# Moving two "low part" subtractions from GpSimd to VectorE in a two-layer residual kernel

## The chip, the cores and the metric

The kernel runs on one core of one Trainium2 chip. The metric is the device time in microseconds of one execution, given as the median of several runs. The profile shows one execution of its own. The engines are called as the profile calls them: PE is TensorE (matmuls), PEld its weight loads, DVE is VectorE, ACT is ScalarE, POOL is GpSimd, and SP is SyncE, which here only issues transfers.

## The reference, cut to what matters

Two layers act on x, 1024 tokens of 512 values, each with a residual:

```python
# layer 0: a dense layer, and eight low-rank experts, two of them chosen per token
base   = einsum('btd,od->bto', x, W)
logits = einsum('btd,ed->bte', x, Wr) + bias_of_the_language
gates  = softmax_of_the_top_2(logits)
x = x + base + 2.0 * einsum('bter,bte,eor->bto', einsum('btd,erd->bter', x, A), gates, B)

# layer 1: the weight is made from eight integer matrices before it is used
W1 = weight + einsum('i,ijk->jk', scale * wscale, wq) + dot(scale, wzp)
b1 = bias   + einsum('i,ij->j',   scale * bscale, bq) + dot(scale, wzp)
x = x + einsum('bsi,oi->bso', x, W1) + b1
```

The matmuls have float32 inputs. Each operand is split into a high part (rounded to the type that the matmul takes) and a low part (the rest, value minus high part), and a product is three matmuls: high by high, high by low, low by high.

## The kernel before, in words

The 1024 tokens are two halves of 512 columns (h = 0, 1). The 512 rows of a contraction are four blocks of 128 (k = 0 to 3), and the 512 outputs are four blocks of 128 (o or m = 0 to 3). All tiles lie in SBUF; the sums of the matmuls lie in the eight banks of PSUM. The residual is an identity added to the weight (`ident`).

Layer 0 makes y, in eight pieces n = 4h + m. `split_y(n)` on ACT (L308 to 311) copies the piece's bank to a high part, and `y_low(n)` on DVE (L457 to 461) subtracts that from the bank: the low part. `hgT` is the transposed, gated output of the experts' first product; `split_hgT(h)` and `hgT_low(h)` (L452 to 455) split it in the same way, and PE's `lora_step(h, m)` needs both parts.

Layer 1's weight lies in the tile `w1`, two row blocks in each half of it. It is made on DVE: `add_delta(k, i)` (L408 to 415) adds wcoef[i] times the integer matrix i to row block k, 32 instructions in all, each waiting for the one before on the same row block (semaphore `dw[k]`). Before that, an identity is added to row blocks 0 and 1 on DVE (`add_identity0`) and to row blocks 2 and 3 on POOL (L279 to 284); the latter waits for the third delta of row block 2 and the first of row block 3, and DVE waits for it (`ident1_s`, L510) before it goes on with row block 3. When a row block has all eight deltas, ACT's `split_w1(k)` (L313 to 316) makes its high part. The low part `w1_lo` is a subtraction of 128x512 elements. Before the change POOL makes it for row blocks 0 and 1 (L273 to 277), and DVE for row blocks 2 and 3 (`w1_low`, L463 to 467).

No scheduler orders the work: each engine runs its own list in the order written, and semaphores join the lists. DVE's list after the routing is L494 to L522: deltas of row blocks 0 and 1, one delta of row block 2, four `y_low`, `hgT_low(1)`, three deltas, four more `y_low`, eleven deltas, `w1_low(2)`, the last delta, `w1_low(3)`, and at the end half of the last output block.

PE's list for layer 1 is L642 to L667. Row blocks 0 and 1 come first, for all outputs of half 0 (L643 to 646), then for half 1 (L647 to 653). Then it needs row block 2 for half 0, behind the wait at L654, row block 3 for half 0, behind the wait at L657, and row blocks 2 and 3 for half 1. Its waits on W1's low parts are those at L644 (row blocks 0 and 1), L654 and L657. As each output block is done, ACT adds b1 to it and SP stores it; the last half block is done by DVE (L521).

Of the kernel before, what the change touches and what calls it, by code (L numbers as in the profile page):

```python
# [8 lines left out]
D = 512  # L9
# [24 lines left out]
def cond_resid_kernel(nc, x0k0_t, w0k0_t, x1k0_t, xw_t, x1_t, agbe_t, w1_t, wq_t, small_t, out_t):  # L34
    fp32 = mybir.dt.float32
# [4 lines left out]
    ALU = mybir.AluOpType  # L40
# [4 lines left out]
    with ctx:  # L45
        def sb(name, shape, dt=fp32):
            return ctx.enter_context(nc.sbuf_tensor(name, shape, dt))

        def sem(name):
            return ctx.enter_context(nc.semaphore(name))  # L50
# [16 lines left out]
        w1 = sb("w1", [P, PAIRS, PD])  # L67
        w1_hi = sb("w1_hi", [P, PAIRS, PD], f32r)
        w1_lo = sb("w1_lo", [P, PAIRS, PD], f32r)
# [68 lines left out]
        w1_hi_s = sem("w1_hi_s")  # L138
# [15 lines left out]
        hgT_lo_s = sem("hgT_lo_s")  # L154
        y_lo = sem("y_lo")
        dw = [sem(f"dw{k}") for k in range(KC)]
        w1_lo1_s = sem("w1_lo1_s")
        last_out_s = sem("last_out_s")
        dve_step = sem("dve_step")

# [7 lines left out]
        b1_s = sem("b1_s")  # L168
        ident1_s = sem("ident1_s")
        pool_step = sem("pool_step")  # L170
        w1_lo0_s = sem("w1_lo0_s")


        tile_mm = sem("tile_mm")
# [11 lines left out]
        def w0_of(k):  # L186
            return xw[:, k, 0 if k else 1, :]
# [6 lines left out]
        @block.sync  # L194
        def _(sp):
            def load_wq(j):
                if j >= WQ_SLOTS:

                    for k in range(2):
                        sp.wait_ge(dw[k], 2 * (j - WQ_SLOTS + 1))  # L200
                if j == 0:

                    for i in range(2):
                        sp.dma_start(wq[:, 0, i, :], wq_t[0, :, i, :]).then_inc(wq_first_in[i], 16)
                    return
                sp.dma_start(wq[:, j % WQ_SLOTS, :, :], wq_t[j]).then_inc(wq_in[j], 16)


            sp.dma_start(xwf[:, 0:FIRST], x0k0_t).then_inc(x0k0_in, 16)  # L209
            sp.dma_start(xwf[:, FIRST:AG + 2 * D], w0k0_t).then_inc(w0k0_in, 16)  # L210
            sp.dma_start(x1[:, 0, :], x1k0_t).then_inc(x1k0_in, 16)
            for k in range(1, KC):
                sp.dma_start(xw[:, k, :, :], xw_t[k - 1]).then_inc(xw_in[k], 16)
            sp.dma_start(agbe[:, :], agbe_t).then_inc(agbe_in, 16)
            sp.dma_start(small[:, :], small_t).then_inc(small_in, 16)
            sp.dma_start(x1[:, 1, :], x1_t[:, 0:D]).then_inc(x1_in[0], 16)
            sp.dma_start(x1[:, 2:KC, :], x1_t[:, D:]).then_inc(x1_in[1], 16)
            for q in range(PAIRS):
                sp.dma_start(w1[:, q, :], w1_t[q]).then_inc(w1_in[q], 16)
                for j in range(q * QUADS, (q + 1) * QUADS):  # L220
                    load_wq(j)
            for n, (h, o, c) in enumerate(OUT_PIECES):
                if n < len(OUT_PIECES) - 1:
                    sp.wait_ge(out_s, n + 1)
                else:
                    sp.wait_ge(last_out_s, 1)
                sp.dma_start(out_t[h, o, :, c], xw[:, o, h, c]).then_inc(out_stored, 16)
            sp.wait_ge(out_stored, 16 * len(OUT_PIECES))

        @block.gpsimd  # L230
        def _(pool):
            steps = [0]

            def link(ins):

                steps[0] += 1
                ins.then_inc(pool_step, 1)
                pool.wait_ge(pool_step, steps[0])

            def constants():  # L240
                pool.wait_ge(small_in, 16)
                nc.gpsimd.tensor_tensor(wcoef[:, :], scale, wscale, ALU.mult).then_inc(wcoef_s, 1)
                nc.gpsimd.tensor_tensor(bcoef[:, :], scale, bscale, ALU.mult)
                pool.wait_ge(sif_s, 1)
                link(nc.gpsimd.tensor_tensor(slen[:, :], scale, sif[:, NW:2 * NW], ALU.mult))
                n = NW // 2
                while n:
                    ins = nc.gpsimd.tensor_tensor(slen[:, 0:n], slen[:, 0:n], slen[:, n:2 * n], ALU.add)
                    link(ins) if n > 1 else ins.then_inc(shift_s, 1)
                    n //= 2  # L250
                link(nc.gpsimd.tensor_tensor(bprod[:, :, :], bcoef[:, :].unsqueeze(1).to_broadcast([P, KC, NW]),
                                             sif[:, 2 * NW:].rearrange("p (k i) -> p k i", k=KC), ALU.mult))
                n = NW // 2
                while n:
                    link(nc.gpsimd.tensor_tensor(bprod[:, :, 0:n], bprod[:, :, 0:n], bprod[:, :, n:2 * n], ALU.add))
                    n //= 2
                link(nc.gpsimd.tensor_tensor(bsum[:, :], bprod[:, :, 0:1].rearrange("p k i -> p (k i)"), bias_o, ALU.add))
                nc.gpsimd.tensor_tensor(b1[:, :], bsum[:, :], shift.to_broadcast([P, KC]), ALU.add).then_inc(b1_s, 1)

            nc.gpsimd.memset(ident[:, :], 0.0).then_inc(ident0, 1)  # L260
            nc.gpsimd.iota(lane[:, :, :], pattern=[[0, TOP_K], [1, E]], base=0, channel_multiplier=0,
                           allow_small_or_imprecise_dtypes=True).then_inc(lane_s, 1)
            pool.wait_ge(ident0, 1)
            nc.gpsimd.affine_select(out=ident[:, :], in_=ident[:, :], compare_op=ALU.not_equal, fill=1.0,
                                    base=0, pattern=[[-1, P]], channel_multiplier=1).then_inc(ident_s, 1)
            pool.wait_ge(ident_s, 1)
            for k in range(1, KC):
                pool.wait_ge(xw_in[k], 16)
                dg = w0_of(k)[:, k * P:(k + 1) * P]
                nc.gpsimd.tensor_tensor(dg, dg, ident[:, :], ALU.add).then_inc(w0_diag, 1)  # L270
            pool.wait_ge(lane_s, 1)
            constants()
            for k in range(2):  # L273
                c = slice(k * D, (k + 1) * D)
                pool.wait_ge(w1_hi_s, k + 1)
                nc.gpsimd.tensor_tensor(w1_lo[:, 0, c], w1[:, 0, c], w1_hi[:, 0, c].bitcast(fp32),  # L276
                                        ALU.subtract).then_inc(w1_lo0_s, 1)

            pool.wait_ge(dw[2], 3)  # L279
            pool.wait_ge(dw[3], 1)  # L280
            for k in range(2, KC):
                c = (k % 2) * D + k * P
                nc.gpsimd.tensor_tensor(w1[:, 1, c:c + P], w1[:, 1, c:c + P], ident[:, :],
                                        ALU.add).then_inc(ident1_s, 1)
# [86 lines left out]
        def _(dve):  # L371
# [36 lines left out]
            def add_delta(k, i):  # L408
                q, j = k // 2, (k // 2) * QUADS + i // 2
                c = slice((k % 2) * D, (k % 2 + 1) * D)  # L410
                dve.wait_ge(wq_in[j] if j else wq_first_in[i], 16)
                if i:
                    dve.wait_ge(dw[k], i)
                nc.vector.scalar_tensor_tensor(w1[:, q, c], wq[:, j % WQ_SLOTS, i % 2, c], wcoef[:, i:i + 1],  # L414
                                               w1[:, q, c], ALU.mult, ALU.add).then_inc(dw[k], 1)
# [36 lines left out]
            def hgT_low(h):  # L452
                dve.wait_ge(hgT_hi_s, h + 1)
                nc.vector.tensor_tensor(hgT_lo[:, h, :], bank[T_BANK][:, :], hgT_hi[:, h, :].bitcast(fp32),
                                        ALU.subtract).then_inc(hgT_lo_s, 1)
# [7 lines left out]
            def w1_low(k):  # L463
                q, c = k // 2, slice((k % 2) * D, (k % 2 + 1) * D)
                dve.wait_ge(w1_hi_s, k + 1)
                nc.vector.tensor_tensor(w1_lo[:, q, c], w1[:, q, c], w1_hi[:, q, c].bitcast(fp32),
                                        ALU.subtract).then_inc(w1_lo1_s, 1)

            dve.wait_ge(w0k0_in, 16)
            nc.vector.tensor_copy(w0_hi[:, 0, P:D], w0_of(0)[:, P:D]).then_inc(w0_first_hi, 1)  # L470
# [31 lines left out]
            for n in range(KC):  # L502
                y_low(n)
            hgT_low(1)
            add_delta(2, 1)
            add_delta(3, 0)
            add_delta(2, 2)
# [10 lines left out]
            h, o, c = OUT_PIECES[-1]  # L518
# [6 lines left out]
        def _(pe):  # L525
# [115 lines left out]

            pe.wait_ge(y_lo, KC)  # L642
            for k in range(2):  # L643
                pe.wait_ge(w1_lo0_s, k + 1)  # L644
                for o in range(KC):
                    l1_step(L1_BANK[0][o], 0, o, k)
            for o in range(KC - 1):  # L647
# [3 lines left out]
            pe.wait_ge(y_lo, 2 * KC)  # L651
            for k in range(2):
                l1_step(LAST_BANK[0], 1, KC - 1, k, OUT_PIECES[LAST_PIECE][2])
            pe.wait_ge(w1_lo1_s, 1)  # L654
            for o in range(KC):
                l1_step(L1_BANK[0][o], 0, o, 2)
            pe.wait_ge(w1_lo1_s, 2)  # L657
            for o in range(KC):
                l1_step(L1_BANK[0][o], 0, o, 3).then_inc(l1_mm, 1)
            for o in range(KC - 1):  # L660
# [62 lines left out]
```

## Time and profile before

| what | value |
|---|---|
| median of 3 runs | 67.6 us (67.01 to 68.47) |
| profiled execution: its own time | 67.1 us |
| profiled execution: its span, first to last instruction | 65.3 us |
| PE busy | 61.7 us, 95% of the span |
| PEld busy | 51.3 us, 79% |
| DVE busy | 44.6 us, 68% |
| ACT busy | 25.7 us, 39% |
| POOL busy | 11.1 us, 17% |

A busy time is the sum over the engine's instructions, whose records may overlap a little. The span is shorter than the execution's own time by 1.8 us, which lie before the first and behind the last instruction. A row of a timeline gives the start in us from the span's start, the time from the first start to the last end, the engine, the line, the operation with its output and inputs, and how many instructions are merged in the row. Names are shortened: `w` is `w1`, `wq` the integer matrices, `w_hi` and `w_lo` W1's parts (or W0's, by line), `act_hi` and `act_lo` the parts of x or y.

### The profile page before, as it was taken

The numbers are of one execution on the slowest core, as the hardware profiler recorded it, in microseconds if no ns is written. First come the engines' busy times: TensorE is split into PE (matmuls) and PEld (weight loads), VectorE is DVE, ScalarE is ACT, GpSimd is POOL, SyncE is SP. The second block draws the span as 40 slices with busy tenths as digits, with TensorE's granted clock in tenths as the row PEclk, the third lists the DMA queues.
The fourth block names the chain that finished last, engine by engine and source line by source line (L and its number), as shares of the span: only waits on it lengthen the run. The fifth ranks groups of instructions, "written<-read, shape, count | busy, mean of one in ns | idle before, by whom it ended". The sixth has DMA issues, their size and how long they took to land.

```text
span 65.3 us, 891 instructions
## 1 busy us (share of the span) xinstructions
PE 61.7 (95%) x306; PEld 51.3 (79%) x306; DVE 44.6 (68%) x97; ACT 25.7 (39%) x46; POOL 11.1 (17%) x26
## 2 busy tenths in 40 slices
PE   5999999999999999999999999999999999999930
PEld 2279888889999888888888888888888888888920
DVE  0029899997979499999999999999999400000020
ACT  5446459876113210810099238200011306944700
POOL 5000352798400000000029305000000000000000
PEclk9999999999999999999999999999999999999999
DMA  0899999999999999999991000000000000794462
GB/s 0 230 351 310 371 407 402 426 399 444 426 431 421 421 404 439 426 426 416 437 421 65 0 0 10 0 0 0 0 0 0 0 0 0 266 375 162 163 238 80
DMA packets 4323, 15.30 MB, mean 234 GB/s; under 512 B 608, under 2 KB 992, under 8 KB 3424
## 3 DMA queue, kind: packets, MB, share of 16 engines
q1 hardware_dynamic: 4320, 15.26, 59.6%
q8 instruction: 2, 0.03, 0.2%
q14 instruction: 1, 0.01, 0.0%
HBM read 13.16 MB, written 2.10 MB: 234 GB/s over the span
## 4 chain that ended last, share of the span: by engine, by line
PE 89%; DMA 5%; DVE 1%; SPq 1%; issue 0%; DVEq 0%
PE bank L529 21%; PE bank L527 21%; PE bank L528 21%; PE bank L550 12%; DMA xwf<-w0k_t 5%; PE bank L584 4%; PE bank L592 4%; PE bank L588 4%; PE bank L563 1%; DVE xwf L521 1%; SPq L209 1%; DVEq L520 0%
## 5 line engine op out<-in xcount | busy, mean ns | idle before, releaser
L414 DVE SCALAR_TENSOR_TENSOR w<-wq,wcoef,w 128x512 f32<-128x512 int32 x32 | 21.8, 746 | 0.4 <-DMA wq<-wq_t 0.3
L527 PE MATMUL bank<-act_hi,w_hi 128*128 128x512 f32 (+1 forms) x56 | 21.2, 379 | 0.0
L529 PE MATMUL bank<-act_hi,w_lo 128*128 128x512 f32 (+1 forms) x56 | 21.0, 375 | 0.0
L528 PE MATMUL bank<-act_lo,w_hi 128*128 128x512 f32 (+1 forms) x56 | 20.9, 374 | 0.0
L529 PEld LDWEIGHTS bank<-act_hi,w_lo 128*128 128x128 f32 x56 | 10.5, 188 | 1.9
L528 PEld LDWEIGHTS bank<-act_lo,w_hi 128*128 128x128 f32 x56 | 10.6, 188 | 1.8
L527 PEld LDWEIGHTS bank<-act_hi,w_hi 128*128 128x128 f32 x56 | 10.6, 188 | 1.8
L521 DVE TENSOR_SCALAR xwf<-bank,b 128x256 f32<-128x256 f32 x1 | 0.5, 484 | 10.6 <-PE bank L529 10.6
L311 ACT CAST act_hi<-bank 128x512 fp32r<-128x512 f32 x8 | 4.6, 593 | 7.4 <-PE bank L529 7.2
L367 ACT ACTIVATE xwf<-bank,b 128x512 f32<-128x512 f32 (+1 forms) x8 | 5.2, 663 | 5.1 <-PE bank L529 5.1
L315 ACT CAST w_hi<-w 128x512 fp32r<-128x512 f32 x4 | 2.5, 623 | 8.8 <-DVE w L414 8.8
L276 POOL TENSOR_TENSOR w_lo<-w,w_hi 128x512 fp32r<-128x512 f32 x2 | 2.6, 1342 | 16.7 <-ACT w_hi L315 16.7
L460 DVE TENSOR_TENSOR act_lo<-bank,act_hi 128x512 fp32r<-128x512 f32 x8 | 5.3, 687 | 0.1
L584 PE MATMUL bank<-act_hi,w_hi 128*128 128x512 f32 x12 | 3.5, 415 | 0.0
L470 DVE CAST w_hi<-xwf 128x384 fp32r<-128x384 f32 x1 | 0.4, 360 | 4.6 <-DMA xwf<-w0k_t 4.6
L572 PE MATMUL bank<-const-bfloat16-1.0 128*128 128x512 bf16 x6 | 2.7, 626 | 0.8 <-PEq L712 0.8
L301 ACT COPY hx<-bank 128x408 f32<-128x408 f32 (+1 forms) x3 | 1.4, 462 | 5.2 <-PE bank L550 5.2
L550 PE MATMUL bank<-agbe,x 128*128 128x136 f32 x24 | 3.4, 279 | 0.0
L295 ACT ACTIVATE w<-w,slen 128x1024 f32<-128x1024 f32 x2 | 2.3, 1153 | 2.5 <-DMA w<-w_t 2.4
L592 PE MATMUL bank<-act_hi,w_lo 128*128 128x512 f32 x12 | 3.2, 390 | 0.0
L588 PE MATMUL bank<-act_lo,w_hi 128*128 128x512 f32 x12 | 3.2, 390 | 0.0
L529 PE MATMUL bank<-hgT_hi,be_lo 128*128 128x512 f32 x8 | 3.1, 390 | 0.0
(67 smaller groups left out, 74.8 us busy)
## 6 DMA issues: line engine op xcount, KB each, us to landing
wq<-wq_t SPq DMA_DIRECT2D x7, 1024.0 KB, 14.5
out_t<-xwf SPq DMA_DIRECT2D x7, 256.0 KB, 2.1
xwf<-xw_t SPq DMA_DIRECT2D x3, 512.0 KB, 6.3
w<-w_t SPq DMA_DIRECT2D x2, 512.0 KB, 12.8
wq<-wq_t SPq DMA_DIRECT2D x2, 512.0 KB, 9.5
x<-x_t SPq DMA_DIRECT2D x1, 512.0 KB, 8.1
agbe<-agbe_t SPq DMA_DIRECT2D x1, 460.0 KB, 7.8
xwf<-w0k_t SPq DMA_DIRECT2D x1, 384.0 KB, 3.4
```

Of the source, the lines that this page charges most:

```text
L311: nc.scalar.copy(act_hi[:, Y_SLOT[h], m, :], bank[L0_BANK[h][m]][:, :]).then_inc(y_hi, 1)
L367: nc.scalar.activation(xw[:, o, h, c], bank[b][:, 0:c.stop - c.start], ACT.Identity, bias=b1[:, o:o + 1]).then_inc(out_s, 1)
L414: nc.vector.scalar_tensor_tensor(w1[:, q, c], wq[:, j % WQ_SLOTS, i % 2, c], wcoef[:, i:i + 1], w1[:, q, c], ALU.mult, ALU.add).then_inc(d ...
L460: nc.vector.tensor_tensor(act_lo[:, Y_SLOT[h], m, :], bank[L0_BANK[h][m]][:, :], act_hi[:, Y_SLOT[h], m, :].bitcast(fp32), ALU.subtract).t ...
L527: nc.tensor.matmul(dst, w_hi, a_hi, start=first, stop=False)
L528: nc.tensor.matmul(dst, w_hi, a_lo, start=False, stop=False)
L529: return nc.tensor.matmul(dst, w_lo, a_hi, start=False, stop=last)
L550: return nc.tensor.matmul(bank[H_GROUP_BANK[g]][:, (n - a) * AG:(n - a + 1) * AG], x_of(h, k)[:, c:c + P], ag_of(k), start=k == 0 and n == ...
L572: nc.tensor.matmul(bank[T_BANK][:, :], ones[:, 0:P], ones, start=True, stop=True)
L584: nc.tensor.matmul(bank[L0_BANK[0][m]][:, :], w0_hi[:, k, m * P:(m + 1) * P], act_hi[:, 0, k, :], start=k == 0, stop=False)
L588: nc.tensor.matmul(bank[L0_BANK[0][m]][:, :], w0_hi[:, k, m * P:(m + 1) * P], act_lo[:, 0, k, :], start=False, stop=False)
L592: nc.tensor.matmul(bank[L0_BANK[0][m]][:, :], w0_lo[:, k, m * P:(m + 1) * P], act_hi[:, 0, k, :], start=False, stop=False)
```

## The change

The two subtractions of row blocks 0 and 1 leave POOL's list and stand on DVE's, right behind `hgT_low(1)` and ahead of the three deltas. The two semaphores on W1's low parts become one, which counts all four in the order in which DVE makes them; PE's waits name the same four parts at the same places.

```diff
-        w1_lo1_s = sem("w1_lo1_s")
+        w1_lo_s = sem("w1_lo_s")
...
-        w1_lo0_s = sem("w1_lo0_s")
...
             constants()
-            for k in range(2):
-                c = slice(k * D, (k + 1) * D)
-                pool.wait_ge(w1_hi_s, k + 1)
-                nc.gpsimd.tensor_tensor(w1_lo[:, 0, c], w1[:, 0, c], w1_hi[:, 0, c].bitcast(fp32),
-                                        ALU.subtract).then_inc(w1_lo0_s, 1)
...
                 dve.wait_ge(w1_hi_s, k + 1)
                 nc.vector.tensor_tensor(w1_lo[:, q, c], w1[:, q, c], w1_hi[:, q, c].bitcast(fp32),
-                                        ALU.subtract).then_inc(w1_lo1_s, 1)
+                                        ALU.subtract).then_inc(w1_lo_s, 1)
...
             hgT_low(1)
+            w1_low(0)
+            w1_low(1)
             add_delta(2, 1)
...
             for k in range(2):
-                pe.wait_ge(w1_lo0_s, k + 1)
+                pe.wait_ge(w1_lo_s, k + 1)
...
-            pe.wait_ge(w1_lo1_s, 1)
+            pe.wait_ge(w1_lo_s, 3)
...
-            pe.wait_ge(w1_lo1_s, 2)
+            pe.wait_ge(w1_lo_s, 4)
```

DVE's list around the second `hgT_low`, before the change (L460 is `y_low`, L454 `hgT_low`, L414 `add_delta`, L466 `w1_low`):

```order
31 L460 TENSOR_TENSOR act_lo<-bank,act_hi 128x512 x4
32 L454 TENSOR_TENSOR hgT_lo<-bank,hgT_hi 128x512
33 L414 SCALAR_TENSOR_TENSOR w<-wq,wcoef,w 128x512 x3
34 L460 TENSOR_TENSOR act_lo<-bank,act_hi 128x512 x4
35 L414 SCALAR_TENSOR_TENSOR w<-wq,wcoef,w 128x512 x11
36 L466 TENSOR_TENSOR w_lo<-w,w_hi 128x512
37 L414 SCALAR_TENSOR_TENSOR w<-wq,wcoef,w 128x512
38 L466 TENSOR_TENSOR w_lo<-w,w_hi 128x512
```

The same place of the changed kernel, whose lines are six lower (L454 is `y_low`, L448 `hgT_low`, L408 `add_delta`, L460 `w1_low`):

```order
31 L454 TENSOR_TENSOR act_lo<-bank,act_hi 128x512 x4
32 L448 TENSOR_TENSOR hgT_lo<-bank,hgT_hi 128x512
33 L460 TENSOR_TENSOR w_lo<-w,w_hi 128x512 x2
34 L408 SCALAR_TENSOR_TENSOR w<-wq,wcoef,w 128x512 x3
35 L454 TENSOR_TENSOR act_lo<-bank,act_hi 128x512 x4
36 L408 SCALAR_TENSOR_TENSOR w<-wq,wcoef,w 128x512 x11
37 L460 TENSOR_TENSOR w_lo<-w,w_hi 128x512
38 L408 SCALAR_TENSOR_TENSOR w<-wq,wcoef,w 128x512
39 L460 TENSOR_TENSOR w_lo<-w,w_hi 128x512
```

Row 33 is new, and all that stood behind `hgT_low` stands two instructions later. On POOL, the end of the list before the change (L258 is the last of b1, L276 the two subtractions, L283 the identities of row blocks 2 and 3):

```order
21 L257 TENSOR_TENSOR bsum<-bprod,small 128x4
22 L258 TENSOR_TENSOR b<-bsum,slen 128x4
23 L276 TENSOR_TENSOR w_lo<-w,w_hi 128x512 x2
24 L283 TENSOR_TENSOR w<-w,ident 128x128 x2
25 L45 UNCONDITIONAL_BRANCH
```

and of the changed kernel:

```order
21 L256 TENSOR_TENSOR bsum<-bprod,small 128x4
22 L257 TENSOR_TENSOR b<-bsum,slen 128x4
23 L277 TENSOR_TENSOR w<-w,ident 128x128 x2
24 L45 UNCONDITIONAL_BRANCH
```

The two subtractions are gone, and the identities follow b1 directly. The lists of PE, ACT and SP hold the same instructions in the same order.

## Rows read from the trace of the kernel before

**Rows 1.** The page: busy time, and two lines of the 40 slices.

```profile
PE 61.7 (95%) x306; PEld 51.3 (79%) x306; DVE 44.6 (68%) x97; ACT 25.7 (39%) x46; POOL 11.1 (17%) x26
...
DVE  0029899997979499999999999999999400000020
...
PEclk9999999999999999999999999999999999999999
```

**Rows 2.** Waits: who waited for what, us in total, times, longest us.

```profile
PE bank L572 <- PEq L712: 0.8, 1, 0.8
...
DVE w_lo L466 <- ACT w_hi L315: 0.7, 1, 0.7
```

**Rows 3.** Chain that ended last, from 49 us: start us, us, what.

```profile
50.91 0.23 PE bank L527
...
62.49 0.13 PE bank L529
62.72 0.48 DVE xwf L521
```

**Rows 4.** Timeline of the weight loads, behind the waits at L644, L648, L654 and L657.

```profile
40.29 0.19 PEld L527 LDWEIGHTS bank<-act_hi,w_hi 128*128 128x128 f32 x1
...
43.01 0.19 PEld L527 LDWEIGHTS bank<-act_hi,w_hi 128*128 128x128 f32 x1
...
45.73 0.19 PEld L527 LDWEIGHTS bank<-act_hi,w_hi 128*128 128x128 f32 x1
...
50.51 0.19 PEld L529 LDWEIGHTS bank<-act_hi,w_lo 128*128 128x128 f32 x1
50.63 0.19 PEld L527 LDWEIGHTS bank<-act_hi,w_hi 128*128 128x128 f32 x1
...
53.27 0.19 PEld L527 LDWEIGHTS bank<-act_hi,w_hi 128*128 128x128 f32 x1
```

**Rows 5.** Timeline of DVE, from the last deltas of row blocks 0 and 1.

```profile
29.42 4.72 DVE L414 SCALAR_TENSOR_TENSOR w<-wq,wcoef,w 128x512 f32<-128x512 int32 x7
34.06 2.60 DVE L460 TENSOR_TENSOR act_lo<-bank,act_hi 128x512 fp32r<-128x512 f32 x4
36.58 0.68 DVE L454 TENSOR_TENSOR hgT_lo<-bank,hgT_hi 128x512 fp32r<-128x512 f32 x1
37.17 2.07 DVE L414 SCALAR_TENSOR_TENSOR w<-wq,wcoef,w 128x512 f32<-128x512 int32 x3
39.30 2.73 DVE L460 TENSOR_TENSOR act_lo<-bank,act_hi 128x512 fp32r<-128x512 f32 x4
41.95 7.37 DVE L414 SCALAR_TENSOR_TENSOR w<-wq,wcoef,w 128x512 f32<-128x512 int32 x11
49.34 0.69 DVE L466 TENSOR_TENSOR w_lo<-w,w_hi 128x512 fp32r<-128x512 f32 x1
49.95 0.75 DVE L414 SCALAR_TENSOR_TENSOR w<-wq,wcoef,w 128x512 f32<-128x512 int32 x1
51.38 0.69 DVE L466 TENSOR_TENSOR w_lo<-w,w_hi 128x512 fp32r<-128x512 f32 x1 [0.69 <-ACT w_hi L315]
62.72 0.48 DVE L521 TENSOR_SCALAR xwf<-bank,b 128x256 f32<-128x256 f32 x1 [10.65 <-PE bank L529]
```

**Rows 6.** Timeline of ACT: parts of W1 and of y.

```profile
34.22 0.63 ACT L315 CAST w_hi<-w 128x512 fp32r<-128x512 f32 x1
...
38.68 2.63 ACT L311 CAST act_hi<-bank 128x512 fp32r<-128x512 f32 x4 [2.36 <-PE bank L529]
48.69 0.62 ACT L315 CAST w_hi<-w 128x512 fp32r<-128x512 f32 x1 [7.38 <-DVE w L414]
50.73 0.62 ACT L315 CAST w_hi<-w 128x512 fp32r<-128x512 f32 x1 [1.42 <-DVE w L414]
```

**Rows 7.** Timeline of POOL: its last four instructions.

```profile
33.92 2.64 POOL L276 TENSOR_TENSOR w_lo<-w,w_hi 128x512 fp32r<-128x512 f32 x2 [16.70 <-ACT w_hi L315]
39.33 0.89 POOL L283 TENSOR_TENSOR w<-w,ident 128x128 f32<-128x128 f32 x2 [2.76 <-DVE w L414]
```

**Rows 8.** Timeline of PE: the last matmul.

```profile
62.33 0.28 PE L529 MATMUL bank<-act_hi,w_lo 128*128 128x256 f32 x1
```

**Rows 9.** Timeline of the weight loads at the start: warm-up, then the first weights.

```profile
1.58 0.15 PEld L572 LDWEIGHTS bank<-const-bfloat16-1.0 128*128 128x128 bf16 x1 [0.28 <-issue]
2.01 0.15 PEld L572 LDWEIGHTS bank<-const-bfloat16-1.0 128*128 128x128 bf16 x1 [0.28 <-issue]
...
3.19 0.95 PEld L550 LDWEIGHTS bank<-xwf 128*128 128x128 f32 x4 [0.61 <-DMA xwf<-x0k_t]
4.57 0.95 PEld L550 LDWEIGHTS bank<-xwf 128*128 128x128 f32 x4 [0.43 <-DMA xwf<-w0k_t]
```

## The prediction

> **What bounds the kernel now.** I read the busy times and the slices first. PE is busy for 61.7 of 65.3 us, and DVE's slices stand at 9 or more from about 23 us until about 50 us [rows 1]: PE is full, and one other engine is nearly full while PE runs. The waits come next. PE's matmuls waited once, for 0.8 us before the first one, and were never again idle; DVE's only wait in the second half, before the last output, is 0.7 us for W1's last high part [rows 2]. The chain that ended last says the same from the other end: an unbroken run of matmuls, then DVE's half block, then a store [rows 3]. So the end is set by PE's list. A microsecond saved on POOL or DVE is worth nothing; a microsecond added on DVE costs what it makes PE wait, and no more.
>
> The question is therefore one of margins: for each wait of PE on W1's low parts, when the weights behind it are due and when DVE hands them over. The first weights of row blocks 0, 1, 2 and 3 are loaded at 40.29, 43.01, 50.63 and 53.27 [rows 4]. Before, POOL had finished both low parts of row blocks 0 and 1 at 33.92 + 2.64 = 36.56 [rows 7], and DVE those of row blocks 2 and 3 at 49.34 + 0.69 = 50.03 and 51.38 + 0.69 = 52.07 [rows 5]. The margins were 3.7, 6.5, **0.60** and 1.20 us. The third is the thin one.
>
> **The change part by part.** *What leaves POOL*: 2.64 us of an engine that sat idle from its b1 until 33.92 and again for 2.76 us ahead of its identities [rows 7]. Nothing waited for it for long, so this is worth 0. The identities start when DVE has done the three deltas behind `hgT_low(1)`, as before (37.17 + 2.07 = 39.24 to 39.33, a hand-over of 0.09).
>
> *What DVE gets*: two subtractions of 128x512 from SBUF, the shape of L466. One lasts 0.69, but what follows starts earlier: L466 at 49.34, the next instruction at 49.95, so 0.61 of DVE's time each; `hgT_low`, the nearest other shape, takes 0.59 (36.58 to 37.17) [rows 5]. Two of them are 1.22, between 1.18 and, if neither overlaps its successor, 1.38. I take 1.22, the same operation on the same tiles. They wait for nothing: the second high part was done at 34.22 + 0.63 = 34.85 [rows 6], long before 37.17.
>
> The Trainium skill has a rule that would make them dearer: "VectorE: DVE Perf Modes", section "The DRAIN you can't avoid", says that the next Vector instruction does not start until the pipe is empty, and adds that one which is not held starts earlier. By its first half each costs its full duration, 1.38 for two and 0.16 more in the sum below; the rows above, with 0.61 between starts of a 0.69 instruction, go by the second half.
>
> *Who is queued behind them on DVE*, in order. (a) Three deltas, at (34.06 - 29.42) / 7 = 0.663 each. (b) The second four `y_low`. Here DVE had some air. The third delta started at 37.17 + 2 x 0.663 = 38.50 and left DVE free at 39.16; `y_low` began at 39.30, held by ACT's first cast of that group, which starts at 38.68. The four then took 41.95 - 39.30 = 2.65, paced by ACT, whose last cast ended at 38.68 + 2.63 = 41.31 [rows 6]; the first four, not held, took 36.58 - 34.06 = 2.52 [rows 5]. So 0.14 + 0.13 = 0.27 of the 1.22 is absorbed: the group would begin at 39.16 + 1.22 = 40.38 and end with ACT ahead of it all the time. (c) The identities on POOL would run from about 40.55 to 41.44, while DVE wants them only at 41.95 + 0.95 = 42.90: 1.4 us of cover. (d) Eleven deltas and `w1_low(2)`, back to back before, now later by 1.22 - 0.27 = 0.95. Their low part is done at 50.03 + 0.95 = 50.98.
>
> *What PE sees.* Row block 0 is ready at about 37.86 (37.17 + 0.69) for 40.29, row block 1 at 38.47 for 43.01: no wait, 2.4 us of cover at the least. The pieces of y of half 1 are 0.95 later, the second of them near 41.7 (40.38 + 0.63 + 0.69) against a first load of half 1 at 45.73 [rows 4]: no wait. Row block 2 is the late one: 50.98, and a hand-over. No row shows one from DVE to PE. From DVE to ACT it is 0.03 (49.95 + 0.75 = 50.70 to 50.73) [rows 5, 6]; the longest is 0.11, from PE to DVE (62.33 + 0.28 = 62.61 to 62.72) [rows 5, 8]. I take 0.03, since it is also a release by DVE. The load that stood at 50.63 starts at 51.01: PE waits **0.38**. Row block 3 is ready at 52.07 + 0.95 = 53.02 for a load at 53.27 + 0.38 = 53.65: no second wait. PE has no gap in which to win back the 0.38, so all of what follows, the stores too, moves by it.
>
> *The sum*: 0 for POOL, 0 for row blocks 0, 1 and 3, +0.38 for row block 2. The bounds of that term: 0.34 with the cheaper instruction; 0.54 with no overlap between the two; 0.62 if nothing of the 1.22 is absorbed, and 0.70 with the long hand-over as well. Below zero is excluded, because PE's list is unchanged and had no gap to lose. The profiled execution took 67.1 us (span 65.3, and 1.8 around it) and would take 67.48. It lies 0.5 under the median of the runs, 67.6, so the forecast for a median is 67.6 + 0.38 = **67.98**, say 68.0.
>
> **The rivals.**
> 1. *The wait stays hidden.* If DVE has 0.4 us more air than I found, or the order of the profile's records near 50.6 us is off by that much, PE's load at 50.63 doesn't move: 67.6. For it: the margin was 0.60, and the shift of 0.95 is only a third of a microsecond over it. Against it: DVE had no other wait from 28 us on, except the one for W1's last high part [rows 2], which comes too late. Chance 0.13.
> 2. *The clock falls.* The only gap in PE's work, at 50.63, makes PE's clock fall to its lower level, and the tail, which is pure matmuls, runs at it. For it: the warm-up's 512-column matmuls stand 0.43 apart (2.01 - 1.58) [rows 9], against 0.23 for those of the chain [rows 3], so there is a slower pace and an engine that has just begun shows it. Against it: the two gaps in the weight loads at the start, 0.61 and 0.43 [rows 9], are as long as the one I expect or longer, and the granted clock reads 9 tenths or more, the level of 2.4 GHz, in every slice, these included [rows 1]. Its price is 0.43 - 0.23 = 0.20 for each such matmul; it decides (2% is 1.35 us, of which 0.38 are there already) from 5 of them on. With fifteen, 3.0 + 0.38: 71.0. Chance 0.04. The Trainium skill, "TensorE: Matmul & The Clock Gate", Part 1, states that the slow clock is the default and that activity releases it; no row here shows it fall back.
> 3. *POOL's absence speeds DVE.* Both engines read SBUF, and with POOL's 2.64 us gone DVE's work beside it could go faster and give back the 1.22. Against it: the four `y_low` beside POOL took 0.63 each, `hgT_low` right behind POOL's end 0.59, and the seven deltas before it 0.663 against (49.34 - 41.95) / 11 = 0.67 with POOL idle [rows 5, 7]. Nothing was slowed. It would give 67.6. Chance 0.03.
>
> That PE might wait for row blocks 0 or 1 is covered by 2.4 us above.
>
> **How the numbers follow.** Forecast 0.80, rivals 0.13, 0.04 and 0.03. The range takes in the hidden wait and the forecast's upper bound of 0.70, with some scatter of a median of such runs (single runs lay between 67.01 and 68.47): 67.6 - 0.3 = 67.3 to 67.6 + 0.70 + 0.3 = 68.6. Only the clock case lies outside, and a rest for scatter. About 2%, 1.35 us, is what a measurement of this kernel tells from no change. The forecast and rivals 1 and 3 lie within it: 0.94. Slower by more: the clock, 0.04. Faster by more has no mechanism: 0.02 for scatter alone.
>
> **What would show it.** In the changed kernel's profile: no row of POOL for `w_lo`; two more rows of DVE behind `hgT_low`, 0.61 apart; the next four `y_low` at a pace of 0.63 from about 40.4; `w1_low` of row block 2 ending near 51.0; one gap in the weight loads of 0.3 to 0.5 us there, released by DVE, with the first load of row block 2 near 51.0; none before row block 3; and the last matmul at 62.7. I'd be wrong if the load stays at 50.63 (rival 1), if matmuls behind the gap stand 0.43 apart (rival 2), or if the deltas behind the two new instructions come less than 0.8 or more than 1.3 us later than before.

## The result, and the profile after

The changed kernel takes **67.47 us** (median of 20 runs, 67.07 to 69.39), the kernel before, run with it, 67.09 (20 runs). The ratio is **1.0064**, 95% interval 1.0040 to 1.0087: a small loss, well under 2%, whose interval leaves out 1. A ratio leaves out, of each kernel, the runs more than 1.5% above that kernel's own fastest: two of twenty on either side here, but in the last group of runs below 11 of the 35 of the kernel before and at most 3 of the 12 of each other kernel, which raises the ratios there. The profiled execution took 67.27 us with a span of 65.5. The page answers to [rows 1]:

```profile
PE 61.9 (95%) x306; PEld 51.3 (78%) x306; DVE 45.4 (69%) x99; ACT 25.7 (39%) x46; POOL 8.3 (13%) x24
...
DVE  0029999997977399999999999999999520000020
...
PEclk9999999999999999999999999999999999999999
```

POOL lost 2.8 us of busy time and two instructions, DVE gained 0.8 and two. PE's busy time hardly moved: a gap of a few tenths in 65 us doesn't show on a page. It shows in the waits of the weight loads, which have a fourth row (us in total, times, longest):

```profile
PEld bank L568 <- issue: 1.8, 5, 0.7
PEld bank L546 <- DMA xwf<-x0k_t: 0.6, 1, 0.6
PEld bank L546 <- DMA xwf<-w0k_t: 0.4, 1, 0.4
PEld bank L523 <- DVE w_lo L460: 0.2, 1, 0.2
```

L523 is the first matmul of a product of three, L460 is `w1_low`. The timeline of the weight loads puts the wait where [rows 4] had the load at 50.63:

```profile
40.16 0.19 PEld L523 LDWEIGHTS bank<-act_hi,w_hi 128*128 128x128 f32 x1
...
50.26 0.19 PEld L524 LDWEIGHTS bank<-act_lo,w_hi 128*128 128x128 f32 x1
50.38 0.19 PEld L525 LDWEIGHTS bank<-act_hi,w_lo 128*128 128x128 f32 x1
50.80 0.19 PEld L523 LDWEIGHTS bank<-act_hi,w_hi 128*128 128x128 f32 x1 [0.23 <-DVE w_lo L460]
...
53.45 0.19 PEld L523 LDWEIGHTS bank<-act_hi,w_hi 128*128 128x128 f32 x1
```

Loads of these half-width steps stand 0.12 apart, so the next was due at 50.50 and came at 50.80: PE was held for **0.30 us**. (The row counts 0.23 of idle time, because it counts from the end of the load before.) Row block 3's load, at 53.45, has no wait. On the matmuls the 0.30 comes in two parts. Before, the first matmul of row block 2 stood 0.12 behind its predecessor, and its successor 0.23 behind it:

```profile
50.63 0.28 PE L529 MATMUL bank<-act_hi,w_lo 128*128 128x256 f32 x1
50.75 0.40 PE L527 MATMUL bank<-act_hi,w_hi 128*128 128x512 f32 x1
50.98 0.40 PE L528 MATMUL bank<-act_lo,w_hi 128*128 128x512 f32 x1
```

After, it comes 0.30 behind its predecessor, 0.18 late, and its successor 0.34 behind it, 0.11 more:

```profile
50.50 0.28 PE L525 MATMUL bank<-act_hi,w_lo 128*128 128x256 f32 x1
50.80 0.50 PE L523 MATMUL bank<-act_hi,w_hi 128*128 128x512 f32 x1
51.14 0.40 PE L524 MATMUL bank<-act_lo,w_hi 128*128 128x512 f32 x1
51.37 0.40 PE L525 MATMUL bank<-act_hi,w_lo 128*128 128x512 f32 x1
```

DVE's timeline, against [rows 5], says why:

```profile
33.94 2.62 DVE L454 TENSOR_TENSOR act_lo<-bank,act_hi 128x512 fp32r<-128x512 f32 x4
36.48 0.68 DVE L448 TENSOR_TENSOR hgT_lo<-bank,hgT_hi 128x512 fp32r<-128x512 f32 x1
37.08 1.28 DVE L460 TENSOR_TENSOR w_lo<-w,w_hi 128x512 fp32r<-128x512 f32 x2
38.28 2.07 DVE L408 SCALAR_TENSOR_TENSOR w<-wq,wcoef,w 128x512 f32<-128x512 int32 x3
40.27 2.48 DVE L454 TENSOR_TENSOR act_lo<-bank,act_hi 128x512 fp32r<-128x512 f32 x4
42.66 7.37 DVE L408 SCALAR_TENSOR_TENSOR w<-wq,wcoef,w 128x512 f32<-128x512 int32 x11
50.06 0.69 DVE L460 TENSOR_TENSOR w_lo<-w,w_hi 128x512 fp32r<-128x512 f32 x1
```

The low part of row block 2 is done at 50.06 + 0.69 = 50.75, and PE's load follows at 50.80, a hand-over of 0.05. On POOL, against [rows 7], only the identities are left:

```profile
40.43 0.88 POOL L277 TENSOR_TENSOR w<-w,ident 128x128 f32<-128x128 f32 x2 [24.00 <-DVE w L408]
```

**How to compare two executions to a few hundredths.** Starts on the span's clock move by some tenths from one execution to the next before layer 1 begins (its first load is at 40.29 before and at 40.16 after). I therefore use the stretch of layer 1, from its first weight load to the start of its last matmul. Before it is 62.33 - 40.29 = 22.04 [rows 4, 8]; after, with the row below, 62.51 - 40.16 = 22.35: 0.31 longer, which is the gap and nothing else.

```profile
62.51 0.28 PE L525 MATMUL bank<-act_hi,w_lo 128*128 128x256 f32 x1
```

Two profiled executions below (the changed kernel's third, and the one with four subtractions) came into layer 1 later than the others, from a delay in layer 0; of them, too, only the stretch is used.

### The profile page after: what moved, and what is told of

The parts are those of the page before. It is cut to its first block, busy times and chain, and to the rows that moved or that the text cites. A ratio compares the mean times of both kernels' runs of the same rounds, so it can differ in the third digit from the quotient of the medians.

```text
span 65.5 us, 891 instructions
## 1 busy us (share of the span) xinstructions
PE 61.9 (95%) x306; PEld 51.3 (78%) x306; DVE 45.4 (69%) x99; ACT 25.7 (39%) x46; POOL 8.3 (13%) x24
## 4 chain that ended last, share of the span: by engine, by line
PE 89%; DMA 5%; DVE 1%; SPq 1%; issue 0%; DVEq 0%
PE bank L523 21%; PE bank L525 21%; PE bank L524 21%; PE bank L546 12%; DMA xwf<-w0k_t 5%; PE bank L580 4%; PE bank L588 4%; PE bank L584 4%; PE bank L559 1%; DVE xwf L517 1%; SPq L208 1%; DVEq L516 0%
## 5 line engine op out<-in xcount | busy, mean ns | idle before, releaser
L408 DVE SCALAR_TENSOR_TENSOR w<-wq,wcoef,w 128x512 f32<-128x512 int32 x32 | 21.8, 747 | 0.4 <-DMA wq<-wq_t 0.4
L523 PE MATMUL bank<-act_hi,w_hi 128*128 128x512 f32 (+1 forms) x56 | 21.4, 381 | 0.0
L525 PE MATMUL bank<-act_hi,w_lo 128*128 128x512 f32 (+1 forms) x56 | 21.0, 375 | 0.0
L523 PEld LDWEIGHTS bank<-act_hi,w_hi 128*128 128x128 f32 x56 | 10.5, 188 | 2.0 <-DVE w_lo L460 0.2
L525 PEld LDWEIGHTS bank<-act_hi,w_lo 128*128 128x128 f32 x56 | 10.5, 188 | 2.0
L454 DVE TENSOR_TENSOR act_lo<-bank,act_hi 128x512 fp32r<-128x512 f32 x8 | 5.0, 684 | 0.1
L277 POOL TENSOR_TENSOR w<-w,ident 128x128 f32<-128x128 f32 x2 | 0.9, 462 | 24.0 <-DVE w L408 24.0
L464 DVE CAST w_hi<-xwf 128x384 fp32r<-128x384 f32 x1 | 0.4, 360 | 4.5 <-DMA xwf<-w0k_t 4.5
L380 DVE TENSOR_TENSOR w_lo<-xwf,w_hi 128x512 fp32r<-128x512 f32 x4 | 3.3, 820 | 0.0
```

The lines of the kernel that those rows point to most:

```text
L380: nc.vector.tensor_tensor(w0_lo[:, k, :], w0_of(k), w0_hi[:, k, :].bitcast(fp32), ALU.subtract).then_inc(w0_lo_s, 1)
L454: nc.vector.tensor_tensor(act_lo[:, Y_SLOT[h], m, :], bank[L0_BANK[h][m]][:, :], act_hi[:, Y_SLOT[h], m, :].bitcast(fp32), ALU.subtract).t ...
L523: nc.tensor.matmul(dst, w_hi, a_hi, start=first, stop=False)
L525: return nc.tensor.matmul(dst, w_lo, a_hi, start=False, stop=last)
```

## The experiments

The theory is **late hand-over**: two more instructions on DVE make row block 2's low part late for PE, and every cost is that wait. The rivals: a **fixed cost** in proportion to what stands on DVE, wherever it stands, and **POOL's absence**, something that an emptier list of POOL changes. Ratios are to the kernel before in the same group of runs; all edits are against the changed kernel.

**The changed kernel again.**

> The changed kernel once more, as the control of this group. Late hand-over (PE waits for the low part of row block 2): one gap of 0.3 us in the weight loads near 50.5 us, released by DVE's subtraction, ratio to the kernel before 1.004 to 1.007. Rival 'fixed cost' (the changed lists or the merged semaphore cost something each time, wherever they stand): the same ratio; this run does not tell them apart, it sets the level for the other three.

Ratio 1.0068 (1.0034 to 1.0102). The gap: due at 50.50 + 0.12 = 50.62, came at 50.88, 0.26 late, and the stretch is 62.58 - 40.28 = 22.30.

**Half of the change.**

```diff
             constants()
+            pool.wait_ge(w1_hi_s, 1)
+            nc.gpsimd.tensor_tensor(w1_lo[:, 0, 0:D], w1[:, 0, 0:D], w1_hi[:, 0, 0:D].bitcast(fp32),
+                                    ALU.subtract).then_inc(w1_lo0_s, 1)
...
             hgT_low(1)
-            w1_low(0)
             w1_low(1)
...
```

(Left out are the semaphore `w1_lo0_s`, and PE's waits, which name it for row block 0 and count one less for the others.)

> Only row block 1's low part is made on DVE, row block 0's stays on POOL. Late hand-over: DVE gets 0.60 us more, of which 0.40 goes into the air of the second group of y_low, so row block 2's low part comes 0.2 us later than before, inside the margin of 0.6: no gap in the weight loads, ratio 1.000 (0.998 to 1.002). Rival 'fixed cost', in proportion to what was moved: half of the loss, ratio 1.003. Rival 'POOL's absence': also about half.

Ratio 1.0017 (0.9983 to 1.0051), whose interval holds both expectations, so the trace decides. DVE's part for row block 2, and PE's loads around its due time (here L464 is `w1_low`, L526 to L528 the three matmuls):

```profile
49.23 0.69 DVE L464 TENSOR_TENSOR w_lo<-w,w_hi 128x512 fp32r<-128x512 f32 x1
```
```profile
50.19 0.19 PEld L528 LDWEIGHTS bank<-act_hi,w_lo 128*128 128x128 f32 x1
50.31 0.19 PEld L526 LDWEIGHTS bank<-act_hi,w_hi 128*128 128x128 f32 x1
```

The low part is done at 49.92, 0.39 ahead of the load, which stands in its place. From layer 1's first load (39.97) `w1_low` of row block 2 starts 9.26 later; before it was 49.34 - 40.29 = 9.05, after 50.06 - 40.16 = 9.90. So the first subtraction costs 0.21 and the second 0.64: the first goes largely into DVE's air. The stretch is 62.00 - 39.97 = 22.03: half of the work moved, none of the cost. In layer 1 a fixed cost is out.

**All of the change, with row block 2 finished one delta earlier.**

```diff
-            for i in range(1, NW - 2):
+            for i in range(1, NW - 3):
                 add_delta(3, i)
                 add_delta(2, i + 2)
-            add_delta(3, NW - 2)
+            add_delta(2, NW - 1)
+            add_delta(3, NW - 3)
             w1_low(2)
+            add_delta(3, NW - 2)
             add_delta(3, NW - 1)
```

> All of the change, but DVE's last deltas in another order: row block 2's last delta stands one place earlier, and its low part with it. Late hand-over: row block 2's low part ends near 50.2 us, before PE's load at 50.5 asks for it; two deltas of one row block in a row cost DVE some 0.1 us each, so row block 3's low part ends near 53.0, just ahead of 53.15: no gap, ratio 1.000 (0.998 to 1.002), 0.3 to 0.4 us under the changed kernel. Rivals 'fixed cost' and 'POOL's absence': still 1.006, since the same instructions stand on the same engines.

Ratio 1.0003 (0.9962 to 1.0044). The timeline of DVE's end of the list, and of PE's load (L460 is `w1_low`, L525 the first matmul of three):

```profile
49.29 0.69 DVE L460 TENSOR_TENSOR w_lo<-w,w_hi 128x512 fp32r<-128x512 f32 x1
49.90 1.60 DVE L408 SCALAR_TENSOR_TENSOR w<-wq,wcoef,w 128x512 f32<-128x512 int32 x2
52.19 0.69 DVE L460 TENSOR_TENSOR w_lo<-w,w_hi 128x512 fp32r<-128x512 f32 x1 [0.69 <-ACT w_hi L309]
```
```profile
50.20 0.19 PEld L525 LDWEIGHTS bank<-act_hi,w_hi 128*128 128x128 f32 x1
...
52.93 0.19 PEld L525 LDWEIGHTS bank<-act_hi,w_hi 128*128 128x128 f32 x1
```

Row block 2 is done at 49.98 for a load at 50.20, row block 3 at 52.88 for one at 52.93. That load was due at 50.20 + (53.27 - 50.63) = 52.84 [rows 4], so it came 0.09 late, and still the stretch is 61.92 - 39.86 = 22.06. The load runs ahead of its matmul, which starts at 53.07: 0.14 behind the load, where before it was 0.23 (53.27 to 53.50):

```profile
53.07 0.40 PE L525 MATMUL bank<-act_hi,w_hi 128*128 128x512 f32 x1
```
```profile
53.50 0.39 PE L527 MATMUL bank<-act_hi,w_hi 128*128 128x512 f32 x1
```

The price of two deltas of one row block in a row shows too: 1.60 for the two at 49.90, against 1.41 for two that take turns, as in the kernel before:

```profile
37.17 1.41 DVE L414 SCALAR_TENSOR_TENSOR w<-wq,wcoef,w 128x512 f32<-128x512 int32 x2
```

All instructions of the change are here, on the same engines, with nothing lost on PE. In layer 1 that takes away both rivals.

**POOL keeps its work too**, into a tile that nobody reads.

```diff
             constants()
+            for k in range(2):
+                c = slice(k * D, (k + 1) * D)
+                pool.wait_ge(w1_hi_s, k + 1)
+                nc.gpsimd.tensor_tensor(spare[:, c], w1[:, 0, c], w1_hi[:, 0, c].bitcast(fp32), ALU.subtract)
...
```

(Left out, here and below, is the declaration of `spare`.)

> All of the change, and POOL makes the two subtractions as well, at its old place, into a spare tile that nobody reads. Late hand-over: the same gap of 0.3 us, ratio 1.006 (1.003 to 1.009); the DVE instructions beside POOL take no longer. Rival 'POOL's absence' (something in POOL's list going empty moved the time): back to 1.000. If POOL's reads of SBUF hold up DVE, the ratio goes over 1.010.

Ratio 1.0103 (1.0062 to 1.0143): over what was expected. But the trace is the changed kernel's: the load due at 50.26 came at 50.56, a gap of 0.30, and the stretch is 62.25 - 39.92 = 22.33. So it was run again:

> The run with POOL's two subtractions kept beside DVE's, once more, because its ratio of 1.010 with few runs lay over the changed kernel's 1.006 to 1.007 while its trace showed the same gap of 0.30 us. Late hand-over: 1.006 (1.003 to 1.009). If POOL's work costs something of its own, again 1.010.

Ratio 1.0011 (0.9970 to 1.0052), stretch 62.44 - 40.07 = 22.37. One kernel, two intervals that don't touch: the scatter between groups, which ran on different chips, is larger than the intervals say. A third time, below, gave 1.0049. The three agree in the trace alone. In the first of the three, POOL's two subtractions took 2.60 beside DVE's `y_low`, and the first group of those took 2.62 for four:

```profile
33.70 2.62 DVE L459 TENSOR_TENSOR act_lo<-bank,act_hi 128x512 fp32r<-128x512 f32 x4
```
```profile
33.59 2.60 POOL L276 TENSOR_TENSOR spare<-w,w_hi 128x512 fp32r<-128x512 f32 x2 [16.02 <-ACT w_hi L314]
```

With POOL idle in the changed kernel it was 2.62 as well. In layer 1's stretch, 22.33, 22.37 and 22.34 with POOL's work and 22.30 to 22.35 without, POOL neither helps nor hurts.

**More of the dose: three subtractions on DVE, then four.** The extra ones go into a spare tile.

```diff
             w1_low(1)
+            for k in range(1):     # 2 for four subtractions
+                c = slice(k * D, (k + 1) * D)
+                nc.vector.tensor_tensor(spare[:, c], w1[:, 0, c], w1_hi[:, 0, c].bitcast(fp32), ALU.subtract)
```

> The change, and one more subtraction of the same shape on DVE behind the two, into a spare tile that nobody reads: three in all. The air of the second y_low group (0.40 us) is used up, so every further 0.60 us on DVE should hold PE up by 0.60. Late hand-over: gap of 0.90 us in the weight loads (0.30 + 0.60), released by DVE's subtraction for row block 2, none ahead of row block 3; ratio to before 1.0135 to 1.016. Rival 'fixed cost', in proportion to the instructions on DVE (1.5 times 0.65%): 1.010.

> The change, and two more subtractions on DVE into the spare tile: four in all. Late hand-over: gap of 1.50 us (0.30 + 1.20), ratio 1.0225 to 1.025. Rival 'fixed cost' (twice 0.65%): 1.013. If the gap made PE's clock fall, the matmuls behind it would stand 0.43 apart instead of 0.23, and the ratio would be 1.05 or more.

Three: ratio 1.0143 (1.0088 to 1.0197), stretch 62.89 - 39.95 = 22.94. Four: 1.0192 (1.0142 to 1.0243), stretch 65.28 - 41.71 = 23.57. The ratio of four lies under the expected 1.0225, which its interval still holds; its stretch is what the expected gap of 1.50 asks for. The weight loads of three, then PE's matmuls of four (L527 to L529 are the three matmuls):

```profile
50.17 0.19 PEld L529 LDWEIGHTS bank<-act_hi,w_lo 128*128 128x128 f32 x1
51.16 0.19 PEld L527 LDWEIGHTS bank<-act_hi,w_hi 128*128 128x128 f32 x1 [0.80 <-DVE w_lo L461]
```

(The second was due at 50.17 + 0.12 = 50.29: 0.87 late.)

```profile
53.56 0.50 PE L527 MATMUL bank<-act_hi,w_hi 128*128 128x512 f32 x1 [1.23 <-DVE w_lo L461]
53.90 0.40 PE L528 MATMUL bank<-act_lo,w_hi 128*128 128x512 f32 x1
54.14 0.40 PE L529 MATMUL bank<-act_hi,w_lo 128*128 128x512 f32 x1
```

| subtractions of row blocks 0 and 1 on DVE | stretch, us | over before, us |
|---|---|---|
| none (before) | 22.04 | 0 |
| one | 22.03 | -0.01 |
| two (the change) | 22.35 | 0.31 |
| three | 22.94 | 0.90 |
| four | 23.57 | 1.53 |

Nothing up to a threshold between one and two, then about 0.6 for each, which is what one takes of DVE's time. That is the shape of a margin that is used up, not of a fixed cost. The margin can be added up: 0.40 of DVE's air (worked out below), and the 0.60 of the prediction less a hand-over of 0.05, make 0.95 us, between the 0.60 of one subtraction and the 1.20 of two. Behind the longest gap the matmuls are 0.34 and then 0.24 apart, not 0.43, and the granted clock stays at 1.00, its upper level:

```profile
52.00:54.00 2.00, 0.77 (x5) 1.00 0.00 0
54.00:58.00 4.00, 4.00 (x19) 1.00 0.00 0
```

(stretch and its length, PE's busy time, number of matmuls, granted clock, and DMA's share and rate.)

**What a comparison of this kernel tells.** Because of the spread above, a last group had the kernel before against itself, and three others with it.

> The kernel before, unchanged, against itself: what the comparison shows where nothing differs. Every theory expects 1.000; how far the ratio stands from it says how small a difference this measurement tells. The run with POOL's subtractions kept gave 1.010 and then 1.001 for one kernel, so I expect up to 0.5% either way.

> The changed kernel again, in the group of the unchanged one and of the one with POOL's subtractions. Late hand-over: gap of 0.30 us in the trace, ratio 1.004 to 1.007 over the unchanged kernel, give or take the scatter that the unchanged kernel shows.

> POOL's two subtractions kept beside DVE's, third time, in one group with the changed kernel. Late hand-over: the changed kernel's ratio, and in the trace 22.3 us from layer 1's first weight load to its last matmul, as there. If POOL's work costs something: 0.4% over the changed kernel; if it gives something: under it by as much.

> The change with row block 2's last delta one place earlier, again. Late hand-over: no gap, 22.0 us from layer 1's first weight load to its last matmul as in the kernel before, ratio 1.000 and 0.4 to 0.6% under the changed kernel of this group.

| kernel | ratio | 95% interval | stretch, us |
|---|---|---|---|
| before, against itself | 1.0035 | 1.0003 to 1.0066 | 62.31 - 40.28 = 22.03 |
| the change | 1.0066 | 1.0024 to 1.0108 | 63.27 - 40.96 = 22.31 |
| POOL's work kept | 1.0049 | 1.0012 to 1.0086 | 62.37 - 40.03 = 22.34 |
| row block 2 earlier | 1.0039 | 1.0000 to 1.0079 | 61.77 - 39.73 = 22.04 |

A kernel against itself stood 0.35% off 1, just outside its own interval, and row block 2 earlier, expected at 1.000 and 0.4 to 0.6% under the changed kernel, stood at 1.0039 and 0.27% under it. The medians of all runs put the kernel against itself at 67.08 and 67.11, on the other side of 1, so part of this comes from which runs a ratio takes in. A ratio of this kernel is good to a few tenths of a per cent, and intervals of 0.3% either way are a little too narrow. The changed kernel gave 1.0064, 1.0068 and 1.0066 in three groups; by the medians of all runs it is 0.38, 0.30 and 0.16 us over the kernel before (67.47 and 67.09, 67.28 and 66.98, 67.27 and 67.11). That it is slower is safe, that it is slower by 0.64 rather than 0.4% is not: the 0.31 of the stretch are 0.46% of 67.09, and whether anything outside layer 1 costs the remaining 0.1 us stays open. The stretch is steadier: 22.03 to 22.06 in five traces without the gap, 22.30 to 22.37 in six with it. No version beats the kernel before: PE's list sets the end, and the best that moving this work can do is to leave PE alone, as the earlier row block 2 does.

## Why the prediction was right or wrong, point by point

**What sets the end** was right: PE's list, with a cost only where DVE hands over late, and the thin margin was the one of row block 2. The gap is in the predicted place, has the predicted releaser, and is the only new one. Row blocks 0, 1 and 3 made no wait, and nothing came back from POOL.

**The size of the wait** was 0.30 in the trace, for 0.38 forecast and 0.34 as its lowest bound. The term that was mis-sized is the air of the second `y_low` group. I took the first group, 2.52 for four, as the pace of an instruction that is not held. It was held itself. ACT's timeline had the third and fourth casts of that group at 34.74, 0.49 apart:

```profile
34.74 1.08 ACT L311 CAST act_hi<-bank 128x512 fp32r<-128x512 f32 x2
```

so the third high part was ready at 34.74 + 0.59 = 35.33, and the kernel before's DVE began the third `y_low` at 35.37, not at 34.06 + 2 x 0.60 = 35.26; a hold of 0.11, too short for a row among the waits:

```profile
35.37 1.29 DVE L460 TENSOR_TENSOR act_lo<-bank,act_hi 128x512 fp32r<-128x512 f32 x2
```

Not held, four take 42.66 - 40.27 = 2.39 in the changed kernel, 0.60 each for the 0.63 forecast. In the kernel before too, when it ran against itself, the first group began later, was not held, and took 36.57 - 34.18 = 2.39:

```profile
34.18 2.48 DVE L460 TENSOR_TENSOR act_lo<-bank,act_hi 128x512 fp32r<-128x512 f32 x4
36.57 0.69 DVE L454 TENSOR_TENSOR hgT_lo<-bank,hgT_hi 128x512 fp32r<-128x512 f32 x1
```

The air was 0.14 + (2.65 - 2.39) = 0.40 instead of 0.27. The rest of the difference is small and cancels in part: 1.20 for the two subtractions instead of 1.22 (-0.02), a hand-over of 0.05 instead of 0.03 (+0.02), `hgT_low` and the deltas 0.01 longer each (+0.02), DVE 0.03 later against PE at `hgT_low`: 3.68 us ahead of layer 1's first load for 3.71 before (+0.03). 0.38 - 0.13 - 0.02 + 0.02 + 0.02 + 0.03 = 0.30. (Two upper bounds of the prediction left out the hand-over of 0.03: 1.22 - 0.60 + 0.03 is 0.65, not 0.62, and with the long hand-over 0.73, not 0.70. Neither came into play.)

**The price of the two subtractions** was right: they stood from 37.08 to 38.28, 0.60 each, and a third took 0.61, each with a duration of 0.69. The Trainium skill's rule of the pipe that empties ("VectorE: DVE Perf Modes", "The DRAIN you can't avoid") would by its first half have made the wait 0.54; its second half, that an instruction which is not held starts earlier, is what this trace shows.

**The forecast of no change is what failed.** The sum said +0.38 us, 0.56% of the median; the runs say +0.38 between the medians, and a ratio of 1.0064. That the two figures of 0.38 agree is luck: the wait in the trace is 0.30, and two more groups of runs had 0.30 and 0.16 between their medians. But the chances put 0.94 on no change, on the sentence "About 2%, 1.35 us, is what a measurement of this kernel tells from no change". No row gave that 2%: the three runs known then lay 2.2% apart, but a median of many is settled far better. With 20 runs of each kernel the interval was 0.24% either way, and a kernel against itself stood 0.35% off, so a loss of 0.64% can be told from none, though its size only roughly. The argument excluded a gain and found a wait of 0.34 to 0.70: it forecast a small loss, and should have said so, not only that the loss would be under 2%. The absolute forecast, 67.98, was 0.5 high for another reason: it was added to the median of 3 runs, 67.6, and the median of 20 runs of the same kernel is 67.09. The profiled execution's own 67.1, which I had set aside as low, was the better base.

**Rival 1, the wait stays hidden**, asked for 0.4 us more air; there was 0.13 more. With one subtraction less, or row block 2 one delta earlier, it is what happens. **Rival 2, the clock**, fell: behind the gap of 0.30 the matmuls were 0.34 and then 0.23 apart, behind one of 1.5 us 0.34 and then 0.24, never 0.43. The granted clock alone, on which the prediction leaned, would not have decided it: it reads 9 tenths or more in the first two slices too, where the warm-up's matmuls stand 0.43 apart [rows 1, 9]. The Trainium skill, "TensorE: Matmul & The Clock Gate", Part 1, lets the clock of an idle engine fall back; no run here shows it. **Rival 3, POOL's absence**, fell with the runs that kept POOL's work.

## What to carry to other kernels

Where one engine runs without a gap, work moved to another costs what it makes the full engine wait: here nothing up to the margin of the first hand-over that it delays, and its full time beyond it. List each wait of the full engine, when it is due, and when the other engine delivers. To know how much of a delay the other engine absorbs, take its pace from instructions that nothing holds up: check each start against the end of what it waits for, since here a hold of a tenth didn't appear as a wait in the list. And compare two executions inside the stage in question: here that showed the gap, 0.25 to 0.30 us, in every trace of the change, where ratios of whole runs scattered by 0.3% and more.

## What the runs showed of the hardware that I had not expected

- The successor of the first matmul behind the wait starts 0.34 later (50.80 to 51.14; the same behind the gaps of three and of four subtractions), against 0.23 or 0.24 for the following ones and 0.23 at the same place without a wait. So a gap shows only in part as idle time in front of the first matmul. Why is not shown.
- A weight load that comes 0.09 late costs next to nothing (stretch 22.06 for 22.04): it had 0.23 in hand before its matmul, and 0.14 were left.
- Two `add_delta` of one row block in a row, the second waiting for the first, took 1.60, where two of different row blocks take 1.41.
